# Rebuilding the opening stage of a causal-attention and expert-choice block: key and query norms in 128-partition blocks, first parts taken from the product banks, shifts sent straight to their rows, and the first expert weights loaded by the sync queue

## The chip, the cores and the metric

The kernel runs on one core of one Trainium2 chip. A core has TensorE (PE, matmul), VectorE (DVE), ScalarE (ACT), GpSimd (POOL) and SyncE (SP, which here only issues transfers). The metric is the device time of one execution in microseconds (us), lower is better. Each kernel is timed in several executions; one more is recorded by the hardware profiler, and every row below comes from that one.

## The reference

The input is x of 2048 tokens by 128 channels. What is computed, cut to its core:

```
xn  = layernorm(x)
q, k, v = split(xn @ W_attn.T + b_attn)            # 16 heads of 8 channels
att = softmax(causal(q @ k.T / sqrt(8)))           # 2048 x 2048 for each head
x1  = (att @ v) @ W_proj.T + b_proj
probs = softmax(xn @ choice_w.T)                   # 2048 x 8
G, I = top_k(probs over tokens, 512)               # each expert takes its 512 likeliest tokens
h   = silu(xn[I] @ w1[e]);  y = h @ w2[e]          # 128 -> 256 -> 128
out = x + x1 + scatter_add(G * y at I)
```

## The kernel before

**Opening stage.** x is loaded in four chunks of 512 tokens (names with `c`, 0 to 3), normalised on DVE (`moments`, L762 to 768; `layernorm`, L770 to 778), transposed on PE (L1131) and copied by ACT into `xnT` (L666). PE forms q and k of a chunk (L1142) and, in the same function, v (L1144); ACT waits for all of it, squares q and k (L697) and copies them with their bias (L699). The scores are computed later in bf16 from three bf16 parts of each fp32 number: part 0 is the rounded value, the remainder is rounded to part 1, the next remainder to part 2 (`cast` on ACT, L675; `remainder` on DVE, L827, and for some on POOL, L584). The parts go to a DRAM tensor `product_dram` (L423) and come back as rows of `q_aug` and `k_aug` in the layout that the scores need (L375, L392).

**The shift.** exp is taken of a score minus a bound on its row: -1.02 times |q| times the largest |k|. The squares are summed per head by a matmul with `head_sel` (L1155, L1161), 16 rows of 512 columns for each chunk; `key_maxima` and `square_bound` (L788 to 814) take running maxima of the keys by tile and multiply; ACT takes the root (L679) and DVE scales it into `shift` (L820), which goes to DRAM (L439) and from there into three rows of `q_aug` (L381). A flag says whether any bound is too large (L851, POOL L587, L855). Every engine branches on it; in the profiled run the branch is not taken.

**What sets the order.** Each engine has its own program, written out by hand; engines and transfers meet by semaphores. Nothing is scheduled by a planner, but the later work of the experts is put at given steps of the main loop by tables (`SEARCH_AT`, `PACK_AT`, `TURNS`). SP carries nearly all transfers, one after the other, in the order of its program.

**Main loop.** Four groups of four heads; in a group four query chunks with 5, 13, 21 and 29 units. In a unit PE computes a score tile (L1216), ACT takes exp of 128x1024 numbers (L743), DVE masks the diagonal (L1057), PE multiplies with the values (L1234). Scores of three units are computed ahead. The first scores of a chunk in PE's program wait until its `q_aug` rows are there. In the steps of the first two groups DVE searches the routing thresholds and builds the lists of tokens (`token`, L1020).

**Experts.** From a given step on, at fixed distances, each expert has its turns: PE transposes its gathered tokens (L1276), multiplies with w1 and w2 (L1283, L1290), POOL scatters the result (L652). `fetch` (L621 to 631) on POOL's queue issues four gathers and two weight loads for an expert. Before the first scatter, experts 0 to 3 are fetched; after expert e's scatter, expert e+4.

Of the kernel before, what the change touches and what calls it, by code (L numbers as in the profile page):

```python
# [15 lines left out]
def block_kernel(nc, x, w_attn, b_attn, w_proj, b_proj, choice_w, w1, w2, out):  # L16
# [10 lines left out]
    PIECES = [(0, N), (N, T)]  # L27
# [116 lines left out]
    with ctx:  # L144
# [21 lines left out]
        kT = sb("kT", [P, T])  # L166
        parts = sb("parts", [P, 2, 3, T], BF16)
# [7 lines left out]
        chunk_max = sb("chunk_max", [H, NC])  # L175
        flag_max = sb("flag_max", [H, 2])
        flag = sb("flag", [H, 1], I32)
# [3 lines left out]
        head_sel = sb("head_sel", [P, H], BF16)  # L181
        shift = sb("shift", [H, T], BF16)

        kk_tile = sb("kk_tile", [H, 3, PRE + NT])
        kk_max = kk_tile[:, 2, PRE:]
        m_space = sb("m_space", [P, T])
        bound_sq = m_space[0:H, :]
        causal = sb("causal", [P, P])
        probs = sb("probs", [P, PB, HG, N])
        bound = probs[0:H, 1, :, :].rearrange("h a n -> h (a n)")  # L190
# [22 lines left out]
        zero_rows = hT[0:H, :, :].rearrange("h f t -> h (f t)").bitcast(BF16)  # L213
# [58 lines left out]
        s_fmax = sem("bound_max_ready")  # L272
        s_fall = sem("bound_max_shared")
# [13 lines left out]
        s_wt = sem("weights_T_ready")  # L287
        s_xt_ps = sem("xn_transposed")
        s_xt = sem("xnT_ready")
        s_qkv_ps = sem("qkv_product")  # L290
        s_q = sem("q_ready")
        s_k = sem("k_ready")
# [6 lines left out]
        s_norm = [sem(f"{x}_norms_product") for x in ("key", "query")]  # L299
        s_mm = sem("bound_squared_ready")  # L300
# [3 lines left out]
        s_cast = [[sem(f"{x}_part_cast{i}") for i in range(2)] for x in SIDES]  # L304
        s_rem = [[sem(f"{x}_remainder{i}") for i in range(2)] for x in SIDES]
        s_dram = [sem(f"parts_in_dram{i}") for i in range(2)]
        s_restage = sem("first_rows_restaged")
        s_early = sem("parts_in_dram_for_maxima")
        s_kmax = sem("key_norms_read")
        s_cmax = sem("chunk_bound_max_ready")  # L310
# [24 lines left out]
        s_got = [sem(f"expert_loaded{i}") for i in range(XB)]  # L335
        s_xgT_ps = sem("gathered_transposed")
# [21 lines left out]
        SPREAD_BANK = [4, 5, 7, 6]  # L358

# [3 lines left out]
        N_PIECE_DMAS = [2 * 3 + 2, 2 * 2 * 3 + 1]  # L363
# [4 lines left out]
        N_CONST = 9  # L368
# [31 lines left out]
        def _(sp):  # L400
            x_t = x[0].rearrange("(n p) c -> p n c", p=P)
            for c in range(NC):
# [10 lines left out]
            sp.wait_ge(s_const, 1)  # L413
            sp.dma_start(shift_rows[:, 1:NSH, :], zero_rows.unsqueeze(1).broadcast_to([H, NSH - 1, T]))\
              .then_inc(s_dram[0], 16)

            def store_part(i, side, part, done, cols):
# [3 lines left out]
                a, b = cols or PIECES[i]  # L421
                sp.wait_ge(s_cast[side][i], part + 1)
                sp.dma_start(part_rows[side, :, rows[0]:rows[-1] + 1:step, a:b],  # L423
                             parts[:, side, part, a:b].unsqueeze(1).broadcast_to([P, len(rows), b - a]))\
                  .then_inc(done, 16)

            def store_parts(i, some, done, cols=None):
                for part in some:
                    for side in range(2):
                        store_part(i, side, part, done, cols)  # L430

            store_parts(0, range(3), s_dram[0])
# [3 lines left out]
            def store_shifts(i, done):  # L436
                a, b = PIECES[i]
                sp.wait_ge(s_shift, i + 1)
# [97 lines left out]
        def _(pool):  # L536
# [104 lines left out]
            for e in range(XB):  # L641
                fetch(e)
# [723 lines left out]
```

## Time and profile before

| | us |
|---|---|
| three timed runs | 357.05, 353.66, 355.99 |
| their median | 355.99 |
| the profiled execution, whole | 356.92 |
| its span, first to last instruction | 355.0 |
| ACT busy in the span | 289.2 (81%) |
| PE busy in the span | 307.7 (87%) |
| DVE busy in the span | 186.9 (53%) |
| POOL busy in the span | 121.7 (34%) |

The span is 1.9 us shorter than the profiled execution; this part lies outside the instructions. Times in the rows count from the start of the span. A row of a list of instructions in order of time begins with the start and the duration of the merged run of equal instructions (from the first one's start to the last one's end), and ends in brackets with the idle time before it and what ended that. Instructions of one engine overlap somewhat, so that the distance of two starts is a little less than a duration. The granted clock of TensorE was 0.50 of full speed (1.2 GHz) in the windows from 40 to 54 us and 1.00 (2.4 GHz) from 75 to 150 us.

### The profile page before, as it was taken

How to read it: one execution, taken by the hardware profiler on the slowest of the kernel's cores; microseconds unless marked ns; L12 is line 12 of the kernel's file. 1: busy time of each engine (PE TensorE's matmuls, PEld its weight loads, DVE VectorE, ACT ScalarE, POOL GpSimd, SP SyncE). 2: the span in 40 equal slices, each digit the busy share in tenths (PEclk: the TensorE clock that was granted, in tenths of full speed). 3: DMA queues.
4: the chain of work that ended last, by engine and by line, in shares of the span. 5: the costliest groups of instructions: out<-in, count | busy, mean ns of one | idle time of the engine just before them, and what ended most of it. 6: DMA issues, size and time to landing. Idle time of an engine off the chain costs nothing.

```text
span 355.0 us, 6205 instructions
## 1 busy us (share of the span) xinstructions
PE 307.7 (87%) x2430; PEld 105.7 (30%) x2430; DVE 186.9 (53%) x406; ACT 289.2 (81%) x328; POOL 121.7 (34%) x122
## 2 busy tenths in 40 slices
PE   0885759888899899986999799999999999999983
PEld 0552712211212332321232232423233241423262
DVE  5939973777967979540316334152236443433164
ACT  1197857879999999995999679898999989899910
POOL 8310200740000000048738548384836006242400
PEclk9999556999999999998999899999999999999996
DMA  6026269497101311014325414144425204050318
GB/s 178 0 92 205 58 203 374 139 210 94 55 22 47 91 39 55 3 47 134 110 69 95 124 16 90 38 62 106 59 75 98 73 30 65 5 90 1 30 62 237
DMA packets 35745, 31.78 MB, mean 90 GB/s; under 512 B 3704, under 2 KB 30544, under 8 KB 35712
## 3 DMA queue, kind: packets, MB, share of 16 engines
q1 hardware_dynamic: 27248, 24.00, 21.3%
q0 software_dynamic: 8464, 7.35, 14.0%
q8 instruction: 20, 0.33, 0.4%
q14 instruction: 13, 0.11, 0.1%
HBM read 14.36 MB, written 16.97 MB: 88 GB/s over the span
## 4 chain that ended last, share of the span: by engine, by line
PE 48%; DVE 18%; ACT 15%; issue 8%; DMA 5%; POOL 2%; SPq 2%; another core or an unknown queue 1%; ACTq 0%; DVEq 0%
PE bank L1234 24%; PE bank L1216 12%; ACT probs L743 12%; PE bank L1290 5%; DVE probs L1057 4%; PE bank L1283 3%; DMA xn<-total_dram 1%; DVE passed L942 1%; POOL parts L627 1%; DVE y_acc L1078 1%; PE bank L1276 1%; DVE above L954 1%; DVE cand L951 1%; PE bank L1142 1%; DVE xn L776 1%
## 5 line engine op out<-in xcount | busy, mean ns | idle before, releaser
L743 ACT ACTIVATE probs<-bank 128x1024 f32<-128x1024 f32 x272 | 256.0, 1056 | 27.0 <-PE bank L1216 25.6
L1234 PE MATMUL bank<-probs,v_grp 128*32 128x512 f32 (+3 forms) x1280 | 150.7, 553 | 10.0 <-DVE probs L1057 8.1
L1216 PE MATMUL bank<-q_aug,k_aug 51*128 51x512 bf16 (+3 forms) x640 | 90.1, 360 | 4.0 <-ACT probs L743 2.0
L652 POOL DMA_INDIRECT total_dram<-m_space,token x32 | 51.8, 1620 | 73.8 <-DVE m_space L1043 66.5
L1057 DVE TENSOR_TENSOR probs<-probs,causal 128x512 f32<-128x512 f32 (+1 forms) x80 | 44.8, 582 | 41.9 <-ACT probs L743 41.6
L627 POOL DMA_INDIRECT parts<-xn_dram,token x32 | 32.6, 1020 | 86.9 <-DVE gate L1024 77.5
L1216 PEld LDWEIGHTS bank<-q_aug,k_aug 51*128 51x128 bf16 x640 | 22.2, 95 | 119.4 <-ACT probs L743 85.6
L1234 PEld LDWEIGHTS bank<-probs,v_grp 128*32 128x32 f32 x1280 | 27.3, 109 | 61.2 <-issue 35.0
L1033 DVE COPY m_space<-bank 128x512 f32<-128x512 f32 x16 | 11.0, 690 | 27.2 <-PE bank L1283 22.2
L1078 DVE COPY y_acc<-bank 128x512 f32<-128x512 f32 x16 | 11.0, 690 | 21.5 <-PE bank L1234 18.7
L1043 DVE TENSOR_TENSOR m_space<-bank,gate 128x512 f32<-128x512 f32 x8 | 5.5, 690 | 32.0 <-PE bank L1290 32.0
L1290 PE MATMUL bank<-w_x,hT 128*128 128x128 f32 x128 | 18.8, 290 | 2.9 <-DVE hT L1036 2.9
L1013 DVE TENSOR_TENSOR onehot<-lane,low 128x1024 bf16<-128x1024 bf16 x16 | 18.9, 1218 | 0.0
L1290 PEld LDWEIGHTS bank<-w_x,hT 128*128 128x128 f32 x128 | 15.6, 192 | 8.3 <-issue 4.5
L1283 PE MATMUL bank<-xgT,w_x 128*128 128x512 f32 x32 | 18.0, 645 | 0.0
L728 ACT ACTIVATE th<-m_space 128x512 f32<-128x512 f32 x16 | 10.3, 642 | 2.5 <-issue 1.8
L1036 DVE SCALAR_TENSOR_TENSOR hT<-th,m_space 128x512 f32<-128x512 f32 x16 | 11.0, 685 | 2.4 <-ACT th L728 1.3
L942 DVE TENSOR_REDUCE passed<-bank 128x24 f32<-128x384 f32 x15 | 8.3, 554 | 6.7 <-PE bank L1244 6.7
L1030 DVE COPY xgT<-bank 128x512 f32<-128x512 f32 x8 | 5.5, 689 | 10.8 <-PE bank L1276 5.7
L1142 PE MATMUL bank<-xnT,wT 128*128 128x512 f32 x16 | 9.6, 728 | 0.8 <-ACT xnT L666 0.8
L1178 PE MATMUL bank<-cwT,xnT 128*128 128x8 f32 x32 | 7.0, 362 | 2.3 <-DVE m_space L810 2.3
L666 ACT ACTIVATE xnT<-bank 128x512 f32<-128x512 f32 x4 | 2.4, 597 | 7.9 <-PE bank L1131 7.9
(133 smaller groups left out, 221.8 us busy)
## 6 DMA issues: line engine op xcount, KB each, us to landing
y_dram<-y_acc SPq DMA_DIRECT2D x16, 256.0 KB
q_aug<-product_dram SPq DMA_DIRECT2D x32, 96.0 KB
k_aug<-product_dram SPq DMA_DIRECT2D x32, 96.0 KB, 2.2
w_x<-in_L_ffn_w_dram POOLq DMA_DIRECT2D x16, 128.0 KB
product_dram<-parts SPq DMA_DIRECT2D x4, 384.0 KB, 3.2
product_dram<-parts SPq DMA_DIRECT2D x6, 256.0 KB, 3.2
product_dram<-parts SPq DMA_DIRECT2D x2, 768.0 KB, 5.2
x_sb<-in_L_attn_x_dram SPq DMA_DIRECT2D x4, 256.0 KB, 3.8
```

The source lines that it names most:

```text
L627: pool.indirect_dma_start(x_got[:, i, t, :], None, xn_dram, bass.IndirectOffsetOnAxis(ap=token[:, e, t:t + 1], axis=0))\
L652: pool.indirect_dma_start(total_dram, bass.IndirectOffsetOnAxis(ap=token[:, e, t:t + 1], axis=0), y_exp[:, e % 2, t, :], None, compute_op= ...
L743: act.activation(dst, src, ACT.Exp, scale=SCALE).then_inc(s_exp, 1)
L942: search_step(dve.reduce_sum(passed[:, :, :], counts, AX.X))
L1013: dve.tensor_tensor(onehot[:, n % OB, :, :], lane[:, :].unsqueeze(1).broadcast_to([P, E, P]), low[:, n, :].unsqueeze(2).broadcast_to([P, E ...
L1057: dve.tensor_tensor(tile, tile, causal[:, :].unsqueeze(1).unsqueeze(1).broadcast_to([P, 2 * len(pairs), len(places), P]), ALU.min).then_in ...
L1078: dve.tensor_copy(y_acc[:, c % 2, :], acc).then_inc(s_accfree, 1)
L1142: pe.matmul(flat(f + i), wT[:, i, :], xnT[:, c * N:(c + 1) * N], start=True, stop=True)
L1216: last = pe.matmul(scores[(NU * g + u) % SB][:, a, at:at + width], k_aug[HEAD_ROWS[a], p, j * P:(j + 1) * P], q_aug[HEAD_ROWS[a], p, c * N ...
L1234: last = pe.matmul(acc[32 * h:32 * h + 32, first:first + width], v_grp[:, g % 2, j, h, :], probs[:, (NS * g + k) % PB, h, at:at + width], ...
L1283: pe.matmul(spare, w1_x[:, e % XB, f * P:(f + 1) * P], xgT[:, :], start=True, stop=True)\
L1290: last = pe.matmul(spare[:, t * C:(t + 1) * C], hT[:, f, t * P:(t + 1) * P], w2_x[:, e % XB, f, :], start=(f == 0), stop=(f == FH - 1))
```

## The change

In the order of the program:

- SP loads chunk 0 of x, then the weights, then chunks 1 to 3. Three constants that were written over large areas are replaced by small ones: the 16x2048 zeros by 16x512, and the fill of the whole of `k_aug` by two transfers from `ones_pp`. `head_sel` becomes 128x240.
- PE's program is rewritten: transposes of two chunks first, q and k without v, and router logits and values taken chunk by chunk in between. The squares are summed with 16 rows for each block of 256 tokens, so that the sums of q and of k take 128 partitions by 256 columns each, in one bank.
- One key maximum per head is taken over all keys. It is spread over the partitions with two transposes and one matmul, and one root gives all shifts.
- ACT writes part 0 straight from the product bank, DVE takes the remainder from the bank too; the fp32 copies of q and k are gone. The pieces that go to DRAM are now 512, 512 and 1024 columns.
- The shifts of chunk 0 for the first four heads go straight to `q_aug` in eight transfers; eight more put all shifts into DRAM.
- The weights of experts 0 to 3 are loaded by SP after the last staging of group 0. POOL fetches experts 0 and 1, waits for the first transposed tokens, fetches 2, and after expert e's scatter fetches e+3.

```diff
-    PIECES = [(0, N), (N, T)]
+    PIECES = [(0, N), (N, 2 * N), (2 * N, T)]
...
+        VALUES_BANK = [2, 5, 1, 4]
...
+            load_x(0)
             sp.dma_start(w_rows[:, 0:3, :], w_attn.rearrange("(i p) c -> p i c", p=P)).then_inc(s_w, 16)
             sp.dma_start(w_rows[:, 3, :], w_proj).then_inc(s_w, 16)
             sp.dma_start(cw_rows[:, :], choice_w).then_inc(s_w, 16)
+            for c in range(1, NC):
+                load_x(c)
...
+            store_parts(1)
+            sp.wait_ge(s_dram[0], 16 * N_PIECE_DMAS)
             stage_products(sp, 0, chunk(0), s_stage_q[0])
             stage_k(sp, 0, chunk(0), s_stage_k[0])
-            store_shifts(1, s_dram[1])
+            sp.wait_ge(s_shift, 1)
+            for h in range(HG):
+                for b in range(N // BLOCK):
+                    sp.dma_start(q_aug[HALF * (h % 2) + ROWS:HALF * (h % 2) + ROWS + 1, h // 2,
+                                       BLOCK * b:BLOCK * (b + 1)], shift[H * b + h:H * b + h + 1, :])\
+                      .then_inc(s_stage_q[0], 16)
+            for b in range(NB):
+                sp.dma_start(shift_rows[:, 0, BLOCK * b:BLOCK * (b + 1)], shift[H * b:H * (b + 1), :])\
+                  .then_inc(s_shiftsent, 16)
+            store_parts(2)
+            sp.wait_ge(s_shiftsent, 16 * (1 + NB))
             sp.wait_ge(s_flag, 1)
...
-            stage_shifts(sp, 0, chunk(0), s_stage_q[0])
-            store_parts(1, range(3), s_dram[1], (N, 2 * N))
-            sp.wait_ge(s_dram[1], 16 * (N_PIECE_DMAS[1] - 6))
+            sp.wait_ge(s_dram[1], 16 * N_PIECE_DMAS)
             stage_q(sp, 0, chunk(1), s_stage_q[1])
             stage_k(sp, 0, chunk(1), s_stage_k[1])
-            store_parts(1, range(3), s_dram[1], (2 * N, T))
-            sp.wait_ge(s_dram[1], 16 * N_PIECE_DMAS[1])
+            sp.wait_ge(s_dram[2], 16 * N_PIECE_DMAS)
...
+            for e in range(XB):
+                sp.dma_start(w1_x[:, e, :], w1[e]).then_inc(s_wx[e], 16)
+                sp.dma_start(w2_x[:, e, :, :], w2[e].rearrange("(f p) c -> p f c", p=P)).then_inc(s_wx[e], 16)
...
-            pool.memset(k_aug[:, :, :], 1.0).then_inc(s_const, 1)
...
+            pool.wait_ge(s_xn, NC)
             step(pool.memset(future[:, :], 0.0))
...
-            for e in range(XB):
-                fetch(e)
+            fetch(0)
+            fetch(1)
+            pool.wait_ge(s_xgT, 1)
+            fetch(2)
...
-                if e + XB < E:
-                    fetch(e + XB)
+                if e + 3 < E:
+                    fetch(e + 3)
...
+            def first_part(c, side):
+                act.activation(parts[:, side, 0, chunk(c)], flat(3 * (c % 2) + 1 - side), ACT.Identity,
+                               bias=b_qk[:, 1 - side:2 - side]).then_inc(s_cast[side][c], 1)
...
+            act.wait_ge(s_norm, 2 * NC)
+            act.wait_ge(s_keycol, 1)
+            act.activation(bound[:, :], flat(7)[:, BLOCK:2 * BLOCK], ACT.Sqrt, scale=key_col[:, 0:1])\
+               .then_inc(s_mb, 1)
...
+            dve.wait_ge(s_norm, 2 * NC)
+            for side in range(2):
+                last = dve.reduce_max(most[:, side:side + 1], flat(7)[:, BLOCK * side:BLOCK * (side + 1)], AX.X)
+            last.then_inc(s_cols, 1)
+            remainder(3, 0)
+            remainder(3, 1)
+            dve.wait_ge(s_rows, 1)
+            small_step(dve.reduce_max(most_row[:, :, :], flat(0)[0:1, 0:2 * P].rearrange(
+                "o (s b h) -> o s h b", s=2, h=H), AX.X))
+            dve.tensor_copy(key_row[:, :].rearrange("o (b h) -> o b h", h=H),
+                            most_row[:, 0, :].unsqueeze(1).broadcast_to([1, NB, H])).then_inc(s_keyrow, 1)
+            value_rows(1)
+            dve.wait_ge(s_keycol_ps, 1)
+            dve.tensor_copy(key_col[:, :], flat(0)[:, 0:1]).then_inc(s_keycol, 1)
...
+            dve.wait_ge(s_mb, 1)
+            dve.tensor_scalar(shift[:, :], bound[:, :], -1.02, None, ALU.mult).then_inc(s_shift, 1)
```

**How the order moves, PE, from the second chunk's products to the last squares.** In the rows `xnT,wT` 128x512 are q and k, `wT,xnT` 128x128 are values, `cwT,xnT` are router logits, `probs,head_sel` are the sums of squares. Before:

```order
L1142 MATMUL bank<-xnT,wT 128x512 x2
L1144 MATMUL bank<-wT,xnT 128x128 x4
L1155 MATMUL bank<-probs,head_sel 16x512
L1161 MATMUL bank<-probs,head_sel 16x512
L1142 MATMUL bank<-xnT,wT 128x512 x2
L1144 MATMUL bank<-wT,xnT 128x128 x4
L1155 MATMUL bank<-probs,head_sel 16x512
L1161 MATMUL bank<-probs,head_sel 16x512
L1155 MATMUL bank<-probs,head_sel 16x512
L1161 MATMUL bank<-probs,head_sel 16x512
L1178 MATMUL bank<-cwT,xnT 128x8 x16
```

Now:

```order
L1150 MATMUL bank<-xnT,wT 128x512 x2
L1176 MATMUL bank<-cwT,xnT 128x8 x4
L1159 MATMUL bank<-wT,xnT 128x128 x4
L1168 MATMUL bank<-probs,head_sel 128x256 x4
L1176 MATMUL bank<-cwT,xnT 128x8 x4
L1159 MATMUL bank<-wT,xnT 128x128 x4
L1168 MATMUL bank<-probs,head_sel 128x256 x4
L1204 MATMUL bank<-ident,most 1x128 x2
L1176 MATMUL bank<-cwT,xnT 128x8 x4
L1208 MATMUL bank<-ident,key_row 128x1
L1159 MATMUL bank<-wT,xnT 128x128 x4
L1176 MATMUL bank<-cwT,xnT 128x8 x4
```

Half of the values and half of the logits now stand between the last q and k and the last squares, and the other half around the three small matmuls of the key maximum.

**SP, from the shift of chunk 0 to the staging of chunk 1.** Before (the rows of the branch that is not taken left out, they stand between the two pieces):

```order
L439 DMA shift_dram<-shift 16x1536
L451 TENSOR_LOAD flag
```

```order
L381 DMA q_aug<-shift_dram 3x2x512 x2
L423 DMA product_dram<-parts 128x3x512
L423 DMA product_dram<-parts 384x1x512
L423 DMA product_dram<-parts 128x2x512 x2
L423 DMA product_dram<-parts 128x512 x2
L375 DMA q_aug<-product_dram 48x2x512 x2
```

Now, again ahead of the branch and behind it:

```order
L469 DMA q_aug<-shift 1x16x16 x8
L473 DMA shift_dram<-shift 16x256 x8
L447 DMA product_dram<-parts 128x3x1024
L447 DMA product_dram<-parts 384x1x1024
L447 DMA product_dram<-parts 128x2x1024 x2
L447 DMA product_dram<-parts 128x1024 x2
L479 TENSOR_LOAD flag
```

```order
L385 DMA q_aug<-product_dram 48x2x512 x2
L391 DMA q_aug<-shift_dram 3x2x512 x2
L402 DMA k_aug<-product_dram 48x2x512 x2
```

The stores of chunk 1 moved ahead of the shift; sixteen small transfers and the six stores of chunks 2 and 3 now stand between the shift and the staging of chunk 1.

**POOL, the first fetches of the experts.** `parts<-xn_dram,token` is a gather of 128 tokens, `w_x` are weights, `total_dram<-m_space` is a scatter. Before:

```order
L627 DMA parts<-xn_dram,token 128x128 x4
L630 DMA w_x<-in_L_ffn_w_dram 128x256
L631 DMA w_x<-in_L_ffn_w_dram 128x2x128
L627 DMA parts<-xn_dram,token 128x128 x4
L630 DMA w_x<-in_L_ffn_w_dram 128x256
```

Now:

```order
L640 DMA parts<-xn_dram,token 128x128 x12
L668 DMA total_dram<-m_space,token 2048x128 x4
L640 DMA parts<-xn_dram,token 128x128 x4
L668 DMA total_dram<-m_space,token 2048x128 x4
L640 DMA parts<-xn_dram,token 128x128 x4
L644 DMA w_x<-in_L_ffn_w_dram 128x256
```

The weights of the first four experts left this queue, and one expert fewer is fetched ahead of the first scatter.

## Rows read from the trace of the kernel before

**Rows 1.** List of ACT's instructions in order of time, opening stage and first units.

```profile
18.62 0.68 ACT L697 ACTIVATE probs<-bank,b_qk 128x512 bf16<-128x512 f32 x1
...
45.45 4.66 ACT L743 ACTIVATE probs<-bank 128x1024 f32<-128x1024 f32 x5
54.24 1.94 ACT L743 ACTIVATE probs<-bank 128x1024 f32<-128x1024 f32 x2 [4.13 <-PE bank L1216]
```

**Rows 2.** Windows: length, busy PE, PEld, DVE, ACT, POOL (instructions), granted clock, DMA share, GB/s.

```profile
125.00:150.00 25.00, 24.13 (x269) 7.46 (x266) 19.01 (x21) 24.56 (x27) 0.00 (x0) 1.00 0.09 31
150.00:175.00 25.00, 20.91 (x166) 5.21 (x168) 6.68 (x14) 20.14 (x23) 16.71 (x19) 0.93 0.32 87
```

**Rows 3.** List of SP's transfer issues in order of time.

```profile
0.82 2.08 SPq L403 DMA_DIRECT2D x_sb<-in_L_attn_x_dram  x4
...
40.95 0.34 SPq L439 DMA_DIRECT2D shift_dram<-shift  x1
42.78 0.60 SPq L381 DMA_DIRECT2D q_aug<-shift_dram  x2
...
53.05 6.69 SPq L423 DMA_DIRECT2D product_dram<-parts  x6
63.89 0.81 SPq L375 DMA_DIRECT2D q_aug<-product_dram  x2
```

**Rows 4.** Chain that ended last, two transfers of it: start, length.

```profile
51.91 1.64 DMA q_aug<-shift_dram
...
160.40 2.93 DMA w_x<-in_L_ffn_w_dram
```

**Rows 5.** List of PE's instructions in order of time.

```profile
11.94 3.75 PE L1142 MATMUL bank<-xnT,wT 128*128 128x512 f32 x4 [0.78 <-ACT xnT L666]
...
18.82 1.94 PE L1142 MATMUL bank<-xnT,wT 128*128 128x512 f32 x4
20.60 1.05 PE L1144 MATMUL bank<-wT,xnT 128*128 128x128 f32 x8
...
37.55 7.00 PE L1178 MATMUL bank<-cwT,xnT 128*128 128x8 f32 x32 [2.32 <-DVE m_space L810]
...
53.59 1.03 PE L1216 MATMUL bank<-q_aug,k_aug 51*128 51x512 bf16 x4 [0.95 <-DMA q_aug<-shift_dram]
...
163.47 0.63 PE L1276 MATMUL bank<-ident,parts 128*128 128x128 f32 x4 [2.78 <-DMA w_x<-in_L_ffn_w_dram]
164.03 1.47 PE L1234 MATMUL bank<-probs,v_grp 128*32 128x512 f32 x8
...
169.74 1.06 PE L1234 MATMUL bank<-probs,v_grp 128*32 128x512 f32 x8
```

**Rows 6.** List of DVE's instructions in order of time.

```profile
5.04 0.84 DVE L765 BATCH_NORM_STATS2 stats<-x_sb 128x6 f32<-128x128 f32 x4
...
6.39 3.60 DVE L776 TENSOR_SCALAR xn<-x_sb,mv,rstd 128x128 f32<-128x128 f32 x4
...
15.97 1.11 DVE L776 TENSOR_SCALAR xn<-x_sb,mv,rstd 128x128 f32<-128x128 f32 x4
...
26.23 0.67 DVE L793 TENSOR_REDUCE kk_tile<-bank 16x4 f32<-16x512 f32 x1
...
35.23 0.40 DVE L820 TENSOR_SCALAR shift<-probs 16x512 bf16<-16x512 f32 x1
...
45.12 1.75 DVE L827 TENSOR_TENSOR parts<-qT,parts 128x1536 bf16<-128x1536 f32 x1
```

**Rows 7.** List of POOL's instructions in order of time.

```profile
5.65 3.50 POOL L558 MEMSET k_aug<- 115x4096 bf16 x1
...
158.88 0.94 POOL L627 DMA_INDIRECT parts<-xn_dram,token  x1 [0.30 <-issue]
```

**Rows 8.** Transfers of x into `x_sb`: us from issue to landing.

```profile
DMA to landing us min/median/max: 3.0/3.8/4.7
```

More of the change, by code:

```diff
@@ L816, in shifts, with remainder @@
-            def shifts(i, last):
-                a, b = PIECES[i]
-                dve.wait_ge(s_mb, last)
-                dve.tensor_scalar(shift[:, a:b], bound[:, a:b], -1.02, None, ALU.mult).then_inc(s_shift, 1)
-            def remainder(side, i, part):
-                a, b = PIECES[i]
-                src = (kT, qT)[side]
-                dve.wait_ge(s_cast[side][i], part + 1)
-                dst, done = ((src, s_rem), (parts[:, side, 2, :], s_cast))[part]
-                dve.tensor_tensor(dst[:, a:b], src[:, a:b], parts[:, side, part, a:b], ALU.subtract)\
-                   .then_inc(done[side][i], 1)
+            def remainder(c, side):
+                dve.wait_ge(s_cast[side][c], 1)
+                dve.scalar_tensor_tensor(out=(kT, qT)[side][:, chunk(c)], in0=flat(3 * (c % 2) + 1 - side),
+                                         scalar=b_qk[:, 1 - side:2 - side], in1=parts[:, side, 0, chunk(c)],
+                                         op0=ALU.add, op1=ALU.subtract).then_inc(s_rem[side][c], 1)
@@ L846, in _ @@
[L846 to L857 removed]
+            dve.wait_ge(s_bias, 48)
@@ L1164, in _, with logits @@
+            def logits(c):
+                for n in range(TPC * c, TPC * (c + 1)):
+                    last = pe.matmul(flat(6)[:, n * E:(n + 1) * E], xnT[:, n * P:(n + 1) * P], cwT[:, :],
+                                     start=True, stop=True)
+                if c == NC - 1:
+                    last.then_inc(s_logit, 1)
             transpose_xn(0)
+            transpose_xn(1)
             pe.wait_ge(s_wt, 2)
[L1166 to L1173 removed]
@@ L1174, in _ @@
-            norms(NC - 1)
-            pe.wait_ge(s_mm, NC)
-            for n in range(NT):
-                last = pe.matmul(flat(6)[:, n * E:(n + 1) * E], xnT[:, n * P:(n + 1) * P], cwT[:, :],
-                                 start=True, stop=True)
-            last.then_inc(s_logit, 1)
-            pe.wait_ge(s_k, NC)
-            pe.wait_ge(s_q, NC)
+            queries_and_keys(0)
+            transpose_xn(2)
+            queries_and_keys(1)
+            transpose_xn(3)
+            pe.wait_ge(s_const, 3)
@@ new lines, in _ @@
+            norms(0)
+            queries_and_keys(2)
+            norms(1)
+            queries_and_keys(3)
+            logits(0)
+            value_products(0)
+            norms(2)
+            logits(1)
+            value_products(1)
+            norms(3)
+            pe.wait_ge(s_rem[0][2], 1)
+            pe.wait_ge(s_rem[1][2], 1)
+            pe.wait_ge(s_cols, 1)
+            for side in range(2):
+                last = pe.transpose(flat(0)[0:1, side * P:(side + 1) * P], most[:, side:side + 1], ident[:, :])
@@ L1184, in _ @@
+            last.then_inc(s_rows, 1)
+            logits(2)
+            pe.wait_ge(s_keyrow, 1)
+            pe.matmul(flat(0)[:, 0:1], key_row[:, :], ident[0:1, 0:1], start=True, stop=True)\
+              .then_inc(s_keycol_ps, 1)
+            value_products(2)
+            logits(3)
+            value_products(3)
             pe.wait_ge(s_v, NC)
-            pe.wait_ge(s_mm, NC)
             pe.wait_ge(s_flag, 1)
```

353 lines of the change are left out of this document (161 added, 192 removed).

## The prediction

> **What bounds the kernel now.** I read ACT's instructions in order of time first, since ACT does the one thing that the main loop cannot shorten, 272 exponentials. They begin at 45.45, the five of chunk 0 end at 50.11, and ACT then stands idle for 4.13 us until 54.24 [rows 1]. One unit is 4.66/5 = 0.93 us. So the opening stage costs 54.2 us less the five units already done, and from there on the loop is nearly full: in a window of 25 us in the middle ACT is busy 24.56 us and PE 24.13 [rows 2]. The end therefore moves by as much as the start of chunk 1, and by what is gained in stalls of the loop. The largest such stall is at the first expert: between 150 and 175 us ACT is busy only 20.14 us, 4.4 less than in the other window [rows 2].
>
> Next I looked at what releases 54.24. PE's first scores of chunk 1 are at 53.59, and they waited for a transfer into `q_aug` that took 1.64 us from 51.91 [rows 4, 5]. That transfer stands on SP behind the stores of the chunk 1 parts, which were issued only after the flag: the second shift store at 40.95, the staging of chunk 0's shifts at 42.78 [rows 3]. So the bound of the opening is a round trip of parts through DRAM behind the shift and the flag. The shift of chunk 0 itself is ready at 35.23 + 0.40 = 35.63 [rows 6].
>
> Last the expert stall: PE was ready for the first transposes at 163.47 - 2.78 = 160.69 and waited for a weight load issued at 160.40 that took 2.93 us [rows 4, 5]. POOL had issued it behind four gathers, the last at 158.88 [rows 7].
>
> **The change part by part.** I follow the new program to the time T at which the shift is ready, and from there to chunk 1.
>
> *Layernorm.* The first four normalisations take 3.60 us where later ones take 1.11 [rows 6]; the excess of 2.49 lies inside POOL's fill of `k_aug`, 5.65 to 9.15 [rows 7]. That fill is gone. Against it, chunk 1 of x is issued fifth, not second. Four issues take 2.08 us [rows 3], so it goes out at about 0.82 + 4 x 0.52 = 2.9, and landing takes 3.0 to 4.7 [rows 8]: 5.9 to 7.6, I take 6.0, since the bytes ahead of it are the same as ahead of the third load before. DVE handles the moments of chunk 1 ahead of the first normalisation (stats 0.84 and as an estimate 0.4 for the aggregates), so normalisation starts at 7.3, and four of 1.3 with two more moments of 1.25 between end at 15.0. Before, the end was 15.97 + 1.11 = 17.08 [rows 6]. Gain 2 us.
>
> *First q and k.* PE now transposes two chunks ahead of them. Chunk 1 is normalised at 11.2, the transposes take about 1.1, then q and k 3.75, the price of the first ones in the row [rows 5]: ready at 16.2. ACT squared the first chunk at 18.62 before [rows 1], so this is 2.4 us earlier.
>
> *Chunks in turn.* ACT has four passes of at most 0.68 [rows 1] and a copy for each chunk, DVE the remainder from the bank, which PE needs before it may overwrite it. Chunk 0's passes end at 18.5, two copies follow to 20.0, chunk 1's passes end at 22.4, its second remainder (a pass over a 512-column bank, 0.67 [rows 6]) at 23.1. PE then does q and k of chunk 3, 1.94 [rows 5], to 25.0. Behind that its program has two sets of logits and values and two sets of squares ahead of the end of the norms. Values cost 1.05 a chunk at full clock [rows 5]; logits cost 7.00/4 = 1.75 a chunk at the low clock [rows 5] and about half at the full one, between 0.9 and 1.75, I take 1.05; a set of four square sums I estimate at 0.6. Together 4 x 1.05 + 2 x 0.6 = 5.4: the norms end at 30.4.
>
> *Key maximum to shift.* Two column maxima (half of 0.67 each [rows 6]) 0.7, two remainders that stand behind them on DVE 1.3, the row maximum 0.35, two small copies with values between 1.1, root and scaling 0.4 each [rows 6]: 4.1 us, T = 34.5. The clock here is the weak point: at the low clock the same logits and values add up to 2.8 us, T = 37.3; with fewer waits than I counted T = 32.5. I take 34.5, nearest to rows at the full clock. So the whole rebuilt stage makes the shift only 1.1 us earlier than the 35.63 of before.
>
> *Shift to chunk 1.* Behind T on SP stand eight row transfers and eight DRAM stores. The rows nearest to them cost 0.30 (0.60 for two) and 0.34 [rows 3]: 16 x 0.34 = 5.4, to 39.9. Chunk 0's scores can start at 34.5 + 2.7 + 1.64 = 38.8, six us earlier than now, but that is not on the path: its five units end by 45. Then come the six stores of chunks 2 and 3. Their last wait, the second half of the parts by DVE, 1.75 x 1024/1536 = 1.2 each [rows 6], is done by about 40.3, before SP gets there. The same six stores, equal in size, were issued from 53.05 and all landed at 63.89, 10.8 us later [rows 3], with the staging of chunk 1's keys among them, so I take 10.4: landed at 50.3. The staging of chunk 1 stands behind them in SP's queue: issued by 49 (39.9 + 6.69 for the stores, 1.5 for flag and branch as from 41.29 to 42.78, 1.4 for four transfers) it would land 1.64 later at 50.7 [rows 3, 4]; drained behind the stores, 50.9. Free of both the pressure of the queue and the drain it would be 48.8. I take 50.9 against 53.59 [rows 5]: **2.7 us gained**, bounds -0.1 (T = 37.3) and 4.8.
>
> The Trainium skill (DMA: Bandwidth & Descriptors, section on queues, rings and completion order) says that each DMA engine takes a queue's descriptors in ring order. By that rule the staging cannot pass the stores and chunk 1 starts at 50.9; were it not so, at 48.8 and the sum 2.1 us better. No row here shows a staging behind stores that are still moving.
>
> *Chunks 2 and 3* are staged some 13 us earlier than at 63.89 [rows 3]; they are hidden behind chunk 1's 13 units. The eight weight loads on SP stand ahead of group 1's staging, which is needed a whole group later: nothing.
>
> *First expert.* Without the weights PE waits for the last gather, issued at 158.88 [rows 7]. Its landing is not in the rows. If it takes the 2.93 us of the weight load [rows 4], it lands at 161.8 and PE waits 1.1 instead of 2.78: 1.65 gained. If it lands before 160.69, 2.78; if it takes as long as to 163.3, nothing. After the stall eight value matmuls took 1.47 instead of 1.06 [rows 5] with the granted clock at 0.93 of full speed in the window against 1.00 [rows 2]; a short wait may spare that, and the whole loss of the window is 4.4. I take **2.6 us**, between 1.65 and 4.4. All of this moves with the earlier start, since token lists are tied to steps.
>
> *One expert less fetched ahead.* Expert 3's gathers go behind the first scatter. Experts are 9.5 steps apart, 19 units of 0.93 or 17.7 us; gathers and scatters of POOL's queue, eight issues, fit in between. Nothing, and were that cover gone PE would wait there as it did at 160.69.
>
> **Sum.** The profiled execution took 356.92 (span 355.0 and 1.9 outside). Less 2.7 and 2.6 it is 351.6. The median of the three runs is 355.99, 0.9 lower; by that the forecast is 350.7, and I give **350.7**.
>
> **Rivals.**
>
> *The opening gives nothing, the expert part does.* The norms end late because logits and values stand ahead of them, T = 37.3, chunk 1 at 53.7. For it: half of PE's queue there is work that nobody waits for. Against: before, q and k ran at 1.94 from the second chunk on [rows 5], and PE is at least as busy now. 355.99 - 2.6 = 353.4.
>
> *The expert part gives nothing.* The gathers land no earlier than the weights did, or the stall comes back at the next buffer. For it: no row tells how long a gather takes to land. Against: the last one was issued 1.5 us ahead of the weights [rows 4, 7]. 355.99 - 2.7 = 353.3.
>
> *More than forecast.* Staging of chunk 1 is not held by the stores (4.8) and the window of the first expert becomes a full one (4.4): 346.8.
>
> *Slower.* TensorE stays at the low clock in the opening, because its program now waits on ACT and DVE in shorter pieces. q and k of three chunks then cost 3.75 instead of 1.94 each [rows 5], 5.4 more, values and logits 2.8; T becomes about 42, chunk 1 starts at 58.4, 4.8 us later than before. With the expert gain 358.2, without it 360.8. The point from which the change loses in sum is T = 34.5 + 5.3 = 39.8.
>
> *It does not do what it says* is one with the first rival: weights gone from POOL's queue and a fill less are certain, an earlier shift is not.
>
> **Chances.** Forecast 0.42, first rival 0.20, second 0.12, more than forecast 0.15, slower 0.11. The range that holds eight in ten goes from 346.8, the better case, to 356.5, which leaves out the slower one and part of either side. The likeliest case alone is 348.8 to 352.5. About 1% is what a measurement of this kernel tells from no change: below 352.4 lie most of the forecast, the better case and a fifth of the first two rivals, 0.55; above 359.6 the worse half of the slower rival and what I have not thought of, 0.09; between, 0.36.
>
> **What would show it.** Layernorm over by 15, without a long pass. Shift ready at 34.5, with the norms' last matmul at 30.4. The row transfers from there to 37, exponentials from 39.6 to 44.3, then ACT idle until about 51.5, released by the transfer into `q_aug`. At the first expert a PE wait of about 1.1 on a gather and no weight load. Wrong would be: chunk 1 released by something else than SP's staging; T off by more than 2.7 us; a wait of PE on a gather of expert 2 or 3.

## The result and the profile after

| | median, us | runs | against before |
|---|---|---|---|
| before (ten executions, with the three above) | 355.0 | 353.7 to 357.1 | |
| the change | 1675.51 | 1671.22 to 1691.57 | ratio 4.725 [4.708, 4.741] |

The forecast was 350.7. The profiled execution took 1687.9 with a span of 1686.2. Of the eight executions of the run stage_first below, three were in a slower state, over 1.5% above its fastest: its median and ratio leave them out, and its profile is of one of the three.

First the page of the change: the granted clock in 40 slices, the chain that ended last by line, and the costliest groups (busy, mean ns, idle time ahead and its releaser).

```profile
PEclk8555555555555555555555555555555559999999
...
PE bank L1226 19%; SPq L496 19%; DVE half_max L894 12%; DMA shift_dram<-row_shift 8%; PE bank L1265 5%; DVE bank L888 5%; ACT probs L758 3%; PE bank L1247 3%; DMA k_aug<-product_dram 3%; DVE row_max L897 3%; PE bank L1323 1%; DVE probs L1067 1%; PE bank L1316 1%; PE bank L1150 0%
...
L1226 PE MATMUL bank<-k_aug,q_aug 48*128 48x512 bf16 x640 | 318.8, 620 | 909.5 <-DVE row_max L897 484.9
L758 ACT ACTIVATE probs<-bank 128x1024 f32<-128x1024 f32 x272 | 255.9, 1055 | 1365.0 <-PE bank L1247 1356.6
L888 DVE TENSOR_TENSOR bank<-bank,future 128x128 f32<-128x128 f32 x256 | 76.8, 300 | 750.1 <-PE bank L1226 750.1
L894 DVE TENSOR_REDUCE half_max<-bank 128x1 f32<-128x1024 f32 (+7 forms) x384 | 338.7, 910 | 8.8
```

L1226, L888, L894 and L496 stand inside the branch on the flag, and none of them ran in the program before: **the branch is taken**. It computes raw scores for every row of all sixteen heads, takes each row's maximum on DVE and sends the maxima to DRAM as new shifts. Four equal groups show in the windows (columns as in [rows 2]), each of which holds the matmuls of one group.

```profile
40.00:350.00 310.00, 79.69 (x160) 14.84 (x160) 114.97 (x230) 0.00 (x0) 0.00 (x0) 0.50 0.32 16
350.00:660.00 310.00, 79.69 (x160) 14.87 (x160) 114.97 (x230) 0.00 (x0) 0.00 (x0) 0.50 0.31 5
...
1380.00:1686.00 306.00, 279.05 (x2319) 87.17 (x2315) 149.15 (x309) 263.38 (x288) 93.06 (x73) 0.96 0.32 71
```

PE is busy a quarter of that time at the lower clock level, and ACT not at all. The second group starts here:

```profile
399.59 0.60 PE L1226 MATMUL bank<-k_aug,q_aug 48*128 48x512 bf16 x1 [134.50 <-DMA k_aug<-product_dram]
```

The groups start at 64.19, 399.59, 735.16 and 1063.38, so that the first three take 328 to 336 us each (not 310, as an expectation below has it from the windows): 201 us from the first matmul to the last, and then some 130 us in which the maxima go to DRAM (L496) and the next rows are staged. Now single instructions of the change in order of time: DVE's last normalisation, its column maxima and shift; SP; PE's first matmul in the branch; ACT's first exponentials.

```profile
13.52 1.11 DVE L791 TENSOR_SCALAR xn<-x_sb,mv,rstd 128x128 f32<-128x128 f32 x4
29.05 0.76 DVE L848 TENSOR_REDUCE most<-bank 128x1 f32<-128x256 f32 x2 [1.97 <-PE bank L1168]
32.95 0.29 DVE L864 TENSOR_SCALAR shift<-bound 128x256 bf16<-128x256 f32 x1
```

```profile
33.28 5.08 SPq L469 DMA_DIRECT2D q_aug<-shift  x8
38.39 4.54 SPq L473 DMA_DIRECT2D shift_dram<-shift  x8
43.05 6.22 SPq L447 DMA_DIRECT2D product_dram<-parts  x6
52.66 0.93 SPq L385 DMA_DIRECT2D q_aug<-product_dram  x2
```

```profile
64.19 0.60 PE L1226 MATMUL bank<-k_aug,q_aug 48*128 48x512 bf16 x1 [28.10 <-DMA k_aug<-product_dram]
```

```profile
1379.74 4.69 ACT L758 ACTIVATE probs<-bank 128x1024 f32<-128x1024 f32 x5 [1341.72 <-PE bank L1247]
```

Up to the flag all went about as forecast. The exponentials begin at 1379.74 instead of 45.45 [rows 1], and from there the main loop takes 1686.2 - 1379.7 = 306.5 us, where it took 355.0 - 45.45 = 309.5. So the whole loss lies between the flag and the first exponential.

**Why the flag trips.** It compares the largest bound with 35 x sqrt(8) / 1.02 = 97.05. Before, a tile's query norm met the largest key norm of its own and earlier tiles; now it meets the largest of all keys. From the inputs one can work out both: 81.2 with running maxima by tiles of 128 tokens, 169.1 without. The deciding head has its largest query norm in the first tile and its largest key norm in the second. A causal score never multiplies the two; the new bound does. Running maxima by blocks of 256 tokens would give 169.1 too, since the two tiles make up the first block.

### The profile page after: what moved, and what is told of

Same layout as the page of the kernel before. It is cut to its first block, busy times and chain, and to the rows that moved or that the text cites. A ratio compares the mean times of both kernels' runs of the same rounds, so it can differ in the third digit from the quotient of the medians.

```text
span 1686.2 us, 9713 instructions
## 1 busy us (share of the span) xinstructions
PE 623.5 (37%) x3082; PEld 164.4 (10%) x3082; DVE 636.6 (38%) x1318; ACT 282.2 (17%) x323; POOL 107.7 (6%) x109
## 4 chain that ended last, share of the span: by engine, by line
PE 30%; DVE 23%; SPq 20%; issue 12%; DMA 11%; ACT 3%; another core or an unknown queue 1%; ACTq 0%; DVEq 0%
PE bank L1226 19%; SPq L496 19%; DVE half_max L894 12%; DMA shift_dram<-row_shift 8%; PE bank L1265 5%; DVE bank L888 5%; ACT probs L758 3%; PE bank L1247 3%; DMA k_aug<-product_dram 3%; DVE row_max L897 3%; PE bank L1323 1%; DVE probs L1067 1%; PE bank L1316 1%; PE bank L1150 0%
## 5 line engine op out<-in xcount | busy, mean ns | idle before, releaser
L1226 PE MATMUL bank<-k_aug,q_aug 48*128 48x512 bf16 x640 | 318.8, 620 | 909.5 <-DVE row_max L897 484.9
L888 DVE TENSOR_TENSOR bank<-bank,future 128x128 f32<-128x128 f32 x256 | 76.8, 300 | 750.1 <-PE bank L1226 750.1
L894 DVE TENSOR_REDUCE half_max<-bank 128x1 f32<-128x1024 f32 (+7 forms) x384 | 338.7, 910 | 8.8
L1226 PEld LDWEIGHTS bank<-k_aug,q_aug 48*128 48x128 bf16 x640 | 59.4, 119 | 1168.2 <-DVE row_max L897 687.0
L897 DVE TENSOR_REDUCE row_max<-half_max 128x1 f32<-128x1 f32 (+1 forms) x256 | 39.5, 154 | 8.8
```

Of the source, the lines that this page charges most:

```text
L888: dve.tensor_tensor(own, own, future[:, :], ALU.add).then_inc(s_gstep, 1)
L894: last = dve.reduce_max(half_max[:, b:b + 1], row, AX.X)
L897: dve.reduce_max(row_max[:, i:i + 1], half_max[:, 0:len(halves)], AX.X).then_inc(s_gread, 1)
L1226: last = pe.matmul(flat(c), q_aug[PRODUCTS[h % 2], h // 2, n * P:(n + 1) * P], k_aug[PRODUCTS[h % 2], h // 2, c * N:(c + 1) * N], start=Tr ...
```

## Experiments

**1. The flag.** Only its limit is edited, in the change (171, 168) and in the program before (80).

```diff
-    BOUND_LIMIT = 35.0 / SCALE / 1.02
+    BOUND_LIMIT = 171.0      # limit168: 168.0; before_limit80: 80.0 in the program before
```

limit171: 

> The changed kernel with one number changed: the limit that the flag compares with is 171 instead of 97.06. Theory (flag): the changed flag multiplies, for each head, the largest query norm by the largest key norm over all tokens. Worked out from the inputs this product is 169.1, above 97.06, so every engine takes the branch that computes raw scores and their row maxima, 4 groups of about 310 us in the trace. With 171 the branch is skipped and the time is 351 to 355 us: the shift was ready at 33.24 us, the sixteen small transfers behind it took 9.6 us, the six stores ended at 49.27, so chunk 1 should start at about 54, even with before, and the first expert gives 1.6 to 2.6 us. Rival (the rebuilt opening itself costs the time, or the flag reads something that is no norm): above 1600 us as now.

limit168: 

> The changed kernel with the limit at 168, just below the product of 169.1 worked out from the inputs. Theory (flag is the product of the two maxima over all tokens): branch taken, 1660 to 1690 us. Rival (the flag trips by a value that has to do with something else, say stale sums in the bank, well below 168): branch skipped, about 353 us.

before_limit80: 

> The kernel before with one number changed: its limit is 80 instead of 97.06. Its own bound, with running maxima of the keys by tile of 128 tokens, is 81.2 worked out from the inputs. Theory: the branch is taken here too, and costs what it costs in the changed kernel, about 1320 us: 1660 to 1690 us. Rival (the branch is dear only in the changed kernel): well below 1600 us; and if the running bound is not 81.2 but lower, 355 us.

Measured: 361.87 (ratio 1.019 [1.016, 1.022]), 1627.05 and 1645.81 (one run each). So the bound of the change lies between 168 and 171, that of before between 80 and 97, as worked out, and the branch costs either program nearly the same. limit168 is the change but for one constant and yet took 48 us less; in its trace the 48 transfers of the maxima (L496) take SP 7.13 us each in the median, in the change 8.17, and why is open. With the branch away the change is still 1.9% slower, where 1.5% faster was forecast and 351 to 355 expected. The other runs are about that. SP and PE of limit171 at the start of chunk 1:

```profile
32.26 5.09 SPq L469 DMA_DIRECT2D q_aug<-shift  x8
37.39 5.79 SPq L473 DMA_DIRECT2D shift_dram<-shift  x8
43.30 6.82 SPq L447 DMA_DIRECT2D product_dram<-parts  x6
51.95 0.84 SPq L385 DMA_DIRECT2D q_aug<-product_dram  x2
```

```profile
41.22 1.47 PE L1247 MATMUL bank<-q_aug,k_aug 51*128 51x512 bf16 x8 [5.03 <-issue]
...
55.09 1.03 PE L1247 MATMUL bank<-q_aug,k_aug 51*128 51x512 bf16 x4 [8.74 <-DMA q_aug<-shift_dram]
```

The sixteen small transfers take 10.9 us, 0.64 and 0.72 each on average. Chunk 1 starts at 55.09, 1.5 us later than before (53.59 [rows 5]).

**2. The two halves of the change.** opening_only is limit171 with the expert part as before; experts_only is the program before with the new expert part alone.

```diff
 opening_only, against limit171 (fetch of experts 0 to 3 as before)
-            fetch(0); fetch(1); pool.wait_ge(s_xgT, 1); fetch(2)
+            for e in range(XB): fetch(e)      # weights by POOL again, fetch(e + XB)
```

opening_only: 

> The changed kernel with the limit at 171 and the expert part as before (weights of the first four experts on the POOL queue, four fetches ahead of the first scatter). It has the rebuilt opening alone. Theory from the trace of the changed kernel: sixteen small transfers at 0.6 us each behind the shift eat what the earlier shift gives, chunk 1 at about 54 us, 354 to 356 us. Rival (my recorded sum): chunk 1 at 50.9, 352 to 353 us.

experts_only: 

> The program before with only the expert part of the change (first weights of the experts by SP, fetch(2) behind the first transposed copy, expert e+3 fetched behind the scatter of e). Theory A, that the expert part has a cost of its own (eight gathers back to back, then a stall of ACT, DVE and PE): slower than before by about the 2.9 us that stand between the whole change and its opening alone at the raised limit, so 357 to 359. Theory B, that the loss came only from the two parts together: 355, no change. The prediction's own term: 2.6 us faster, 352.4. In the trace A wants PE free of a wait on weights at the first transposes, but the copy of the transposed rows on DVE about 2.5 us after them.

Measured: opening_only 359.00 (1.011 [1.007, 1.014]), experts_only 357.26 (1.007 [1.004, 1.009]). Each half loses by itself, 4.0 and 2.6 us, so neither of the forecast's two gains came about; for the opening both expectations were too low. Where its 4.0 lie the traces don't tell. Chunk 1 comes at 55.47 instead of 53.59, but from the 25th exponential to the 111th the two traces are within 0.1 us of each other, at the last one 0.7 apart, and the profiled executions are 0.4 apart (357.34 and 356.92). The profiled execution of before is 1.9 above its median: in four other profiles with the same opening (experts_only, order_only, weights_only, weights_pause) the exponentials of chunk 1 start 0.5 to 1.7 us earlier than in it. A difference of 1 or 2 us between two single traces therefore shows little.

**3. What holds chunk 1.** Two single edits to opening_only.

```diff
 merged: five transfers of the shift instead of sixteen
-  for h in range(HG): for b in range(N // BLOCK): q_aug[one row, h // 2, block b] <- shift[H*b + h : H*b + h + 1, :]
+  for a in range(2):  for b in range(N // BLOCK): q_aug[one row, :, block b]      <- shift[H*b + a : H*b + HG : 2, :]
-  for b in range(NB): shift_rows[:, 0, block b] <- shift[H*b : H*(b + 1), :]
+  shift_rows[:, 0, :].rearrange("h (b t) -> b h t", t=BLOCK) <- shift[:, :]
 stage_first: the six stores behind the staging of chunk 1
-            store_parts(2)                  # ahead of the flag
+            store_parts(2)                  # behind stage_k of chunk 1
```

merged: 

> The opening of the change alone, limit 171, expert part as before (359.0 measured), and one edit: the sixteen small transfers of the shift become five (four of two rows each into q_aug, one of 128 rows to DRAM). Theory, that chunk 1 starts late because SP issues sixteen transfers at about 0.65 us ahead of the six stores: SP reaches the stores at about 35.5 instead of 44.1, is held there by the last parts on DVE until 40.3, stages chunk 1 at about 44 instead of 52.5; first exponentials of chunk 0 at 38 to 39, of chunk 1 at 47 to 49 instead of 56.1; 351 to 353. Rival, that the price is in rows or bytes and not in the number of transfers: the five take as long as the sixteen, 358 to 359.

stage_first: 

> The opening of the change alone, limit 171, expert part as before (359.0 measured), and one edit: the six stores of the parts of chunks 2 and 3 stand behind the staging of chunk 1, not ahead of it; all sixteen small transfers are kept. Theory, that the stores ahead hold chunk 1 (6.5 us of issue and the drain behind them): chunk 1 is staged at about 45 instead of 52.5, its exponentials start at 47 to 48.5 instead of 56.1, and chunk 2, whose stores land at about 56, is staged by 60, about when chunk 1's units end: 351 to 353. Rival, that the wait is only moved to chunk 2: ACT idles there as long as it did ahead of chunk 1, 357 to 359.

Measured: merged 352.65 (0.9935 [0.991, 0.996]), stage_first 352.68 (0.9935 [0.989, 0.998]). Both theories hold in the time. In the order of events merged missed the first exponentials of chunk 0 (43.2, expected 38 to 39), and stage_first those of chunk 1 (50.7, expected 47 to 48.5). merged, SP and PE:

```profile
32.88 2.62 SPq L468 DMA_DIRECT2D q_aug<-shift  x4
35.53 0.66 SPq L470 DMA_DIRECT2D shift_dram<-shift  x1
36.31 6.79 SPq L446 DMA_DIRECT2D product_dram<-parts  x6
44.97 0.83 SPq L384 DMA_DIRECT2D q_aug<-product_dram  x2
```

```profile
42.55 1.47 PE L1238 MATMUL bank<-q_aug,k_aug 51*128 51x512 bf16 x8 [6.53 <-issue]
...
47.87 1.03 PE L1238 MATMUL bank<-q_aug,k_aug 51*128 51x512 bf16 x4 [0.19 <-DMA q_aug<-shift_dram]
...
56.05 0.34 PE L1266 MATMUL bank<-above,ones_pp 128*128 128x384 bf16 x1 [2.30 <-DVE above L955]
```

A transfer costs about 0.66 us of SP here, whether it moves two rows or 128: the price is one for each transfer, not for each row. Chunk 1 starts at 47.87, 5.7 us earlier than before. In these two traces the gain lasts: at 56.05 PE waits 2.30 us for DVE's threshold search, but at the 25th exponential merged is 5.6 us ahead, at the last one 5.0, and the profiled executions are 5.4 apart (351.52 and 356.92). The medians are only 2.0 apart, since the profiled execution of before is one of its longer ones and that of merged one of its shorter ones.

Chunk 0's scores start at 42.55, and did not move with the shift: 6.53 us of "issue" stand ahead of them, time in which PE waited for nothing that the profile shows. PE's program stands there at the wait for the values (ready at 36.75), the load of the flag and the jump over the branch, and one packet of each of the two instruction queues moved between 39 and 41 us. The Trainium skill (Runtime: NRT & Kernel Launch, Instruction fetch mechanics) says that a taken branch whose target isn't in the fetched window makes the engine wait for a fetch; the idle time and the packets here fit that, but no run separates the jump from the load of the flag. That the stores of chunks 2 and 3 fill the DMA engines meanwhile is not the main reason: in stage_first, where they come later, the idle time is 5.27 us. Before, PE had seven us of router logits queued there [rows 5], and its scores followed them without a gap:

```profile
44.63 1.46 PE L1216 MATMUL bank<-q_aug,k_aug 51*128 51x512 bf16 x8
```

**4. What the expert part loses.** First theory: the second expert's gathers right behind the first's; the wait is put ahead of them. Then the two edits of the expert part alone, on the program before; then a pause.

```diff
 l171_fetchwait, against limit171
-            fetch(0); fetch(1); pool.wait_ge(s_xgT, 1); fetch(2)
+            fetch(0); pool.wait_ge(s_xgT, 1); fetch(1); fetch(2)
 order_only:   before, with fetch(0); fetch(1); wait; fetch(2) and fetch(e + 3); weights still by POOL
 weights_only: before, with the first eight weight loads by SP; fetch(0) to fetch(3) in a row
 weights_pause, against weights_only (in fetch, behind the four gathers)
+                if e < XB:
+                    step(pool.memset(rest[:, :], 0.0))      # 128 x 1664 bf16
```

l171_fetchwait: 

> The whole change with the limit raised to 171 as before, and one edit: the wait for the first transposed copy stands ahead of fetch(1), not ahead of fetch(2). So after four gathers POOL issues nothing until the copy is done. Theory A1, that the stall comes from the second four gathers that run back to back with the first: the copy follows the transposes at once, ACT has no gap of 2 to 3 us near it, and the time falls from 361.9 to about 359, that of the opening alone. Theory A2, that the stall has to do with something else (the place in the program, the weights on SP): the gap stays and the time stays at 361 to 362.

weights_only: 

> The program before with half of the expert part: the first weights of the four buffers by SP, but all four experts fetched in a row as before, so sixteen gathers stand back to back on POOL from about 154 to 174. Theory W, that the 2.6 us which the whole expert part lost (357.3 against 354.7) come from taking the weights out from between the gathers, so that gathers run without a break: 357 or more, with gaps of ACT of 2 to 5 us inside the 20 us of gathers. Theory O, that it comes from the changed order (wait for the copy, expert e+3 only after the scatter of e): 352 to 355, since the wait of PE for the weights (2.78 us before) is gone.

order_only: 

> The program before with the other half of the expert part: weights still by POOL behind each expert's gathers, but fetch(2) behind the first transposed copy and expert e+3 fetched behind the scatter of e. Theory O: 356 to 358. Theory W: no change, 354 to 355.5, with the wait of PE for the weights at the first transposes as before (2 to 3 us).

weights_pause: 

> As weights_only (364.5 against 355.2 before), with one edit: a memset of 1,664 bf16 per partition on POOL, about 1.4 us, behind each expert's four gathers, where the two weight loads stood before. So the weights stay on SP and the gathers are broken up as before. Theory R, that the unbroken run of gathers is what costs: the gaps of ACT of 5 to 6 us between 160 and 176 are gone and the time is 353 to 356. Theory S, that it is the early loads on SP: 363 to 365, as weights_only.

Measured: l171_fetchwait 360.81 (1.019 [1.014, 1.023]), no clear gain; weights_only **364.48** (1.028 [1.024, 1.031]); order_only 354.80 (0.999 [0.996, 1.002]); weights_pause **352.65** (0.994 [0.991, 0.996]). So the order is innocent, and the weights on SP are innocent too: with a memset of 1.5 us where they had stood, the same program is 11.8 us faster. What costs is the unbroken run of gathers. The traces place it at the first expert. From the 111th to the 121st exponential they take:

| run | gathers in a row | us |
|---|---|---|
| before, order_only | 4 | 14.6, 14.6 |
| l171_fetchwait | 4, then 8 | 15.0 |
| limit171, experts_only | 8, then 4 | 17.2, 17.2 |
| weights_only | 16 | 22.8 |
| weights_pause | 4 | 11.5 |

Ten units alone would take 9.3; before and order_only hold PE's wait for the weights besides (2.78 and 2.72 us). So the 2.6 us of the expert part stand here, and in the trace of l171_fetchwait most of them are gone, though its time hardly shows it. ACT of limit171:

```profile
168.24 1.94 ACT L758 ACTIVATE probs<-bank 128x1024 f32<-128x1024 f32 x2 [3.32 <-remote]
172.58 1.94 ACT L758 ACTIVATE probs<-bank 128x1024 f32<-128x1024 f32 x2 [2.40 <-remote]
```

ACT and DVE of weights_only, then ACT of weights_pause (gathers run from 152.24 to 172.41, and from 152.41 to 177.05 with three pauses):

```profile
166.10 1.02 ACT L748 ACTIVATE probs<-bank 128x1024 f32<-128x1024 f32 x1 [5.41 <-remote]
168.21 1.02 ACT L748 ACTIVATE probs<-bank 128x1024 f32<-128x1024 f32 x1 [1.08 <-PE bank L1221]
175.32 1.94 ACT L748 ACTIVATE probs<-bank 128x1024 f32<-128x1024 f32 x2 [6.08 <-remote]
```

```profile
175.40 0.69 DVE L1038 COPY m_space<-bank 128x512 f32<-128x512 f32 x1 [13.61 <-remote]
```

```profile
162.10 4.02 ACT L751 ACTIVATE probs<-bank 128x1024 f32<-128x1024 f32 x4 [1.44 <-issue]
166.01 0.62 ACT L736 ACTIVATE th<-m_space 128x512 f32<-128x512 f32 x1
166.53 3.76 ACT L751 ACTIVATE probs<-bank 128x1024 f32<-128x1024 f32 x4
```

"remote" means that the profile finds no releaser in the core's own engines. PE of weights_only had done its scores and the first product of the expert by 172.2, and still ACT and DVE go on only at 175.3 and 175.4. The stalled PE then falls to the lower clock; two-us windows of weights_only:

```profile
164.00:166.00 2.00, 0.00 (x0) 0.00 (x0) 0.00 (x0) 0.00 (x0) 1.70 (x2) 0.78 0.27 66
166.00:168.00 2.00, 0.82 (x3) 0.39 (x4) 0.00 (x0) 1.02 (x1) 1.39 (x3) 0.50 0.41 126
```

What makes the engines wait is open. No instruction packet landed between 160 and 184 us, and in windows of two us from 160 on the transfers took at most 0.41 of the DMA engines' time, and none from 174 to 184, so neither a fetch nor bandwidth shows in the trace.

**5. A version that keeps the guard.** causal_first is merged and stage_first together, with the flag's limit as it was and the key maximum running by tiles of 128 again (four column maxima, a prefix maximum over eight blocks on one partition, two key columns, two roots). PE loads the flag without first waiting for the values. causal_first80 lowers its limit to 80; causal_pause adds weights_pause.

```diff
+  kk = max over the block's two tiles;  for w in (1, 2, 4): kk[b] = max(kk[b], kk[b - w])     # one partition
+  key_rows: second tile of block b: kk[b];  first tile: max(own, kk[b - 1])
-  one matmul and one root with key_col[:, 0:1]
+  two matmuls and two roots, with key_col[:, t:t + 1] on columns of tile t
-            pe.wait_ge(s_v, NC)       # ahead of the flag
+            pe.wait_ge(s_v, NC)       # behind the jump
```

causal_first: 

> The opening of the change with the limit of the flag as it was (35 / SCALE / 1.02 = 97.06), the expert part as before, and these edits: the largest key norm is taken per tile of 128 tokens and as a running maximum (four columns of maxima, a prefix maximum over eight blocks on one partition, two columns of key maxima, two roots), so that the bound is again 81.2 by the inputs; five transfers of the shift instead of sixteen; chunk 1 staged ahead of the stores of chunks 2 and 3; TensorE judges the flag without first waiting for the values. Theory, that only the lost causality trips the flag: no branch, one pass of about 350 us. The shift comes about 1.2 us later than in the opening with one maximum (33.6 to 34.2), but chunk 0's exponentials start at 42 to 43 as there, since TensorE starts them late anyway, and chunk 1 follows at 47 to 48: 350 to 353. Rival, that the longer chain on one partition is given on to chunk 1: 354 to 357. If the branch is still taken: about 1,650.

causal_first80: 

> As causal_first, but with the flag's limit lowered to 80. If the bound of this version is the one of before (81.2 by the inputs; the program before took its branch at a limit of 80 and not at 97), the branch is taken and the time is 1,620 to 1,660. If its bound is below 80, something in the running maximum leaves keys out, and the time is about 352.

causal_pause: 

> causal_first (352.9) with the edits of weights_pause. If theory R holds, PE no longer waits for weights at the first transposes (2 to 3 us) and no gap takes its place: 350 to 352. If S holds: 360 to 363.

Measured: causal_first 352.93 (0.994 [0.991, 0.996]); causal_first80 1637.69 (one run), so its bound is above 80, as before; causal_pause 350.57, five runs from 350.26 to 352.97 and one of 343.83, too far apart for an interval, with a median 4.6 us below before. causal_first holds both cures of experiment 3 and is no faster than merged alone (352.65), so the two gains don't add up there. PE of causal_first:

```profile
36.48 2.05 PE L1156 MATMUL bank<-wT,xnT 128*128 128x128 f32 x8
39.32 1.46 PE L1247 MATMUL bank<-q_aug,k_aug 51*128 51x512 bf16 x8 [0.78 <-DVE v_all L794]
```

The jump's idle time is gone: the first scores follow the last values' read at once.

## Why the prediction was wrong

**The step that failed is one that it never wrote down: that the branch stays untaken.** The text ahead of it said of the program before that "in the profiled run the branch is not taken", and the prediction carried that over. It priced the flag as time ("1.5 for flag and branch") and the one key maximum as DVE passes, and did not ask what the new maximum does to the value that the flag tests. Even its rival "it does not do what it says" looked at weights and fills alone. The diff showed it: the running maxima (`kk_tile`, `s_kmax`) go and one maximum over all keys comes. Experiment 1 shows the two bounds on either side of 97.05, and the price of the branch: 1675.51 against 361.87 with the branch kept away, 1,314 us.

With the branch kept away, the rest by its own steps:

- *Layernorm, norms, shift*: right. Layernorm over at 14.63 (forecast 15.0) without a long pass, the norms' reader starts at 29.05 (30.4), the shift is ready at 33.24 (34.5). The terms from key maximum to shift add up to 4.25, not 4.1; it took 4.2.
- *Shift to chunk 1*: the sum failed in the sixteen transfers, priced 0.34 each from staging and store rows [rows 3]; they cost 0.64 and 0.72, 10.9 us instead of 5.4. Chunk 1 came at 55.09 instead of 50.9. (The issues add up to 49.5, not 49, and so to a landing at 51.1.) In limit171 this staging did stand behind stores that were still moving (the last landed at 54.22), and PE went on 1.6 us behind the last issue for its rows, as in [rows 4]: a drain added nothing that shows. The mechanism, chunk 1 standing in SP's queue behind small transfers and stores, was right: taking away either brings it to 48 to 50 and the time below before.
- *First expert*: the wait for weights did go (PE idles 0.37 us at the transposes in limit171 and 1.61 on a gather in weights_pause, forecast 1.1), but eight gathers now ran without a break and ACT, DVE and PE stalled instead: 2.6 us lost where 2.6 were forecast as gained. With pauses, the gain is 2.5 (355.17 to 352.65), nearly the forecast; no run shows that it is made up of the forecast's terms.
- *One expert less fetched ahead*: right, order_only moves nothing.
- *Rivals*: "slower" had a low clock in the opening as its mechanism; that did not happen: in limit171 the granted clock is 1.00 up to 28 us, when the norms are summed. Its own terms give T = 42.7, not 42. The low clock that there was, in the branch, came with PE idle three quarters of the time, behind DVE and SP.

Both gains that were forecast exist, then, as merged and weights_pause show, and neither can be had in the form that the change gave them.

## What to carry to other kernels

Where a program branches on data, a change to any value ahead of the branch has to be worked out on the inputs before its time is: the cheaper bound cost a factor of 4.7 here. Count small transfers on a queue singly, at the price of their own kind, and merge them where one access pattern can hold them. Work that is taken out of a queue may have been what kept its neighbours apart: after such a move look at the engines that share nothing with that queue but time.

## What the runs showed of the hardware

- During an unbroken run of sixteen indirect gathers on POOL, ACT idled for 5.4 and 6.1 us at a time, PE for 3.8 and 4.3, and DVE read a product 5.6 us after PE had it ready (weights_only, 9.2 us in sum); a pause of 1.5 us after every four took that away. Runs of eight cost 2.6 us against before (experts_only, limit171).
- SP needed on average 0.57 to 0.82 us for one transfer out of `shift`, with 1, 2, 16 or 128 rows, where the shift store of before took 0.34 [rows 3]. What makes them dearer is open.
- Loading the flag and jumping over the branch went with 5.0 to 6.5 us of idle PE where nothing queued ahead hid it (limit171, opening_only, stage_first, merged), and with none of its own where both stood ahead of the wait for the values (causal_first).
